# Graph and expert kernel: aggregation moved to the step's end, counts moved behind the gate's transposes, first linear layer's half moved between the second layer's blocks

## The diff under test

In the gate's steps TensorE runs layer A two groups ahead, at the end of the step between layer C's two chunks, behind the gate's logits. The logits come behind layer C's first chunk and the turned transposes instead of ahead of them. The counts of the group before come behind the gate's transposes, which stand between layer E's blocks; the first half of layer B stands between layer D's blocks 1 and 2. ScalarE and VectorE are reordered to go with this: layer A's high and low parts lead the step, the slot arithmetic moves behind layer D's last block, and layer norm 1's application is cut in two.

```diff
 # ScalarE, step
+                if not first and not last:
+                    layer_a(i + 1)
                 layer_d(i, 0)
                 layer_d(i, 1)
-                if not last:
+                if first:
                     layer_a(i + 1)
 ...
+                if i + 2 < NG:
+                    ln1_apply(i + 2, range(GB // 2))
                 if 0 <= i - 1 < THIRDS:
                     gate_second(i - 1)
-                if i + 2 < NG:
-                    ln1_apply(i + 2)
 ...
                 layer_e(i)
+                if i + 2 < NG:
+                    ln1_apply(i + 2, range(GB // 2, GB))
 # VectorE, step
+                if not first and not last:
+                    layer_a(i + 1)
                 if not first:
                     residual(g)
-                if slots:
-                    prob_sum(g - 1)
 ...
-                if slots:
-                    prob_inverse(g - 1)
-                    slot_first(g - 1)
 ...
-                if slots:
-                    slot_second(g - 1)
                 layer_d(i, 1)
 ...
-                if slots:
-                    slot_third(g - 1)
-                if not last:
+                if first:
                     layer_a(i + 1)
-                if first:
                     rest_of_start()
                 if slots:
-                    slot_last(g - 1)
+                    prob_sum(g - 1)
+                    prob_inverse(g - 1)
 ...
+                if not first:
+                    layer_d(i, 3)
+                if slots:
+                    slot_first(g - 1)
                 if thirds:
                     gate_rest(g)
-                if not first:
-                    layer_d(i, 3)
+                if slots:
+                    slot_second(g - 1)
 ...
+                if slots:
+                    slot_third(g - 1)
                 if thirds:
                     gate_third(g)
+                if slots:
+                    slot_last(g - 1)
+                if thirds:
                     route_logits(g)
 # TensorE, step
                     nc.tensor.transpose(ps_s[:, 0:E * FC], b1_in[:, :], ...).then_inc(b1_done, 1)
-                if not last:
                     layer_a(i + 1)
+                elif not last:
+                    layer_b(i + 1, range(GB // 2))
                 layer_d(i, 2)
                 layer_d(i, 3)
 ...
                 else:
-                    layer_b(i + 1, range(GB // 2))
-                    if not first:
+                    if first:
+                        layer_b(i + 1, range(GB // 2))
+                    layer_b(i + 1, range(GB // 2, GB))
+                    if i - 1 == THIRDS:
                         gate_t(i - 1)
-                    layer_b(i + 1, range(GB // 2, GB))
                     layer_e(i, range(1))
+                    if 0 <= i - 1 < THIRDS:
+                        gate_t(i - 1)
+                    if 0 <= i - 2 < THIRDS:
+                        gate_counts(i - 2)
+                    layer_e(i, range(1, 2))
                     if i - 1 == THIRDS:
                         gate_logits(i - 1)
-                    layer_e(i, range(1, J2))
+                    layer_e(i, range(2, J2))
                     if i - 1 == THIRDS:
                         gate_counts(i - 1)
+                    layer_c(i + 1, range(J1 - 1))
+                    layer_e_turned(i)
                     if 0 <= i - 1 < THIRDS:
                         gate_logits(i - 1)
-                    layer_c(i + 1, range(J1 - 1))
-                    layer_e_turned(i)
+                    if i + 2 < NG:
+                        if first:
+                            pe.wait_ge(ax_h_set, 2)
+                            pe.wait_ge(ax_l_set, 2)
+                        else:
+                            pe.wait_ge(rest_set, i)
+                        layer_a(i + 2)
                     layer_c(i + 1, range(J1 - 1, J1))
-                    if 0 <= i - 1 < THIRDS:
-                        gate_counts(i - 1)
```

More of the change, by code:

```diff
@@ L548, in gate_exp, with ln1_apply @@
                 nc.scalar.activation(expo[:, :, :], below[:, :, :], ACT.Exp).then_inc(expo_set, 1)
-            def ln1_apply(g):
+            def ln1_apply(g, graphs):
                 act.wait_ge(a_done, g)
                 act.wait_ge(shift1_set, g - 1)
-                for j in range(GB):
+                for j in graphs:
                     nc.scalar.activation(xn[:, j, :], xin[g % 2][:, j, :], ACT.Identity, bias=shift1[:, j:j + 1],
@@ L609, in step @@
                     load_x(i + 3)
+                if not first and not last:
+                    layer_a(i + 1)
                 layer_d(i, 0)
                 layer_d(i, 1)
-                if not last:
+                if first:
                     layer_a(i + 1)
-                if first:
                     act.wait_ge(gw3_in, 16)
                     high(gw3_h[:, :, :], gw3[:, :, :], w_high)
+                elif not last:
+                    layer_b(i + 1, range(1))
                 layer_d(i, 2)
                 layer_d(i, 3)
+                if first:
+                    layer_b(i + 1, range(1))
                 if not last:
-                    layer_b(i + 1, range(1))
+                    layer_b(i + 1, range(1, 2))
                 if not first:
                     gate_t(i - 1)
-                if not last:
-                    layer_b(i + 1, range(1, 2))
+                if i + 2 < NG:
+                    ln1_apply(i + 2, range(GB // 2))
                 if 0 <= i - 1 < THIRDS:
                     gate_second(i - 1)
-                if i + 2 < NG:
-                    ln1_apply(i + 2)
                 if i - 1 >= THIRDS and not last:
```

## The program it belongs to

```python
def _slconv(x, adj, S, W):                     # S is adj as well: the weighting is adj * adj
    support = einsum('bnf,fh->bnh', x, W)
    return einsum('nm,bmh->bnh', adj * S, support)
...
h = relu(_slconv(layernorm(x), adj, adj, W1))  # 128 -> 256
h = relu(_slconv(h, adj, adj, W2))             # 256 -> 512
x = x + _slconv(h, adj, adj, W3)               # 512 -> 128;  x: 64 graphs x 128 nodes x 128
...
logits = layernorm(x) @ gate_w + gate_b        # top-1 gate over 8 experts
idx = argmax(softmax(logits)); prb = its probability
pos = place of the token in its expert's queue; kept = pos < C
hmid = relu(buf @ w1[e] + b1[e]); ybuf = hmid @ w2[e] + b2[e]
x = x + nan_to_num(ybuf[idx, pos] * prb * kept)
```

## Where the time went without the edit

| quantity | value |
|---|---|
| time, median of 3 runs | 396.81 us (396.48 to 396.84) |
| profiled execution, its own time | 397.04 us |
| its span in the profile | 395.3 us |
| TensorE matmul (PE) busy | 384.6 us, 97% |
| VectorE (DVE) busy | 312.1 us, 79% |
| ScalarE (ACT) busy | 260.6 us, 66% |
| GpSimd (POOL) busy | 180.8 us, 46% |
| granted TensorE clock, mean | 0.993 |

### One profiled run, no edit

How to read it: one execution, slowest core, us unless ns; L and a number is a source line. 1 busy time by engine, 2 the same in 40 slices (tenths; PEclk the granted TensorE clock), 3 DMA queues, 4 the chain that set the end, 5 groups by cost and what they waited for, 6 DMA issues and landing times. The chain is left out here.

```text
span 395.3 us, 7766 instructions
## 1 busy us (share of the span) xinstructions
PE 384.6 (97%) x2653; PEld 338.2 (86%) x2653; DVE 312.1 (79%) x1171; ACT 260.6 (66%) x554; POOL 180.8 (46%) x192
## 2 busy tenths in 40 slices
PE   8999999999999999999999999999999999999991
PEld 7788888888888888888888888999899999989890
DVE  4777977988988987987987967889787767677774
ACT  3566476576576566567567544567798888888761
POOL 2221245345345335335335251357777475566465
PEclk9999999999999999999999999999999999999997
DMA  7691524414414423222211206105312132311001
GB/s 232 227 352 55 162 80 134 134 55 135 133 61 128 136 63 126 82 64 64 80 34 51 58 18 168 34 12 141 109 48 68 29 87 62 94 57 34 4 13 44
DMA packets 50200, 36.27 MB, mean 92 GB/s; under 512 B 4644, under 2 KB 44554, under 8 KB 50160
## 3 DMA queue, kind: packets, MB, share of 16 engines
q1 hardware_dynamic: 39216, 25.98, 22.3%
q0 software_dynamic: 4608, 6.64, 5.3%
q10 hardware_dynamic: 6336, 3.15, 2.7%
HBM read 19.52 MB, written 19.17 MB: 98 GB/s over the span
## 5 line engine op out<-in xcount | busy, mean ns | idle before, releaser
L474 POOL DMA_INDIRECT out<-y,res_row x80 | 80.5, 1006 | 44.0 <-issue 28.9
L431 POOL DMA_INDIRECT slots<-row,slot_no x64 | 64.6, 1010 | 38.5 <-DVE slot_no L921 17.6
L523 ACT ACTIVATE h_h<-bank 128x512 fp32r<-128x512 f32 x64 | 38.3, 599 | 59.9 <-PE bank L1195 59.9
L1407 PE MATMUL bank<-w_sb,hid 128*128 128x128 f32 x640 | 76.1, 276 | 0.2
L1407 PEld LDWEIGHTS bank<-w_sb,hid 128*128 128x128 f32 x640 | 73.6, 192 | 0.7 <-ACT hid L601 0.5
L601 ACT ACTIVATE hid<-bank,b_t 128x512 f32<-128x512 f32 (+1 forms) x100 | 55.8, 603 | 19.0 <-PE bank L1195 19.0
L1191 PE MATMUL bank<-ah_h,gw_h 128*128 128x512 f32 x128 | 53.6, 419 | 0.1
L438 POOL TENSOR_TENSOR row<-ve,minus_half 128x4 f32<-128x4 f32 x16 | 16.4, 1022 | 75.4 <-DVE ve L798 75.4
L1195 PE MATMUL bank<-ah_l,gw_h 128*128 128x512 f32 x128 | 50.6, 396 | 0.0
L1192 PE MATMUL bank<-ah_h,gw_l 128*128 128x512 f32 x128 | 50.5, 395 | 0.0
L757 DVE SCALAR_TENSOR_TENSOR h_l<-bank,h_h 128x512 fp32r<-128x512 f32 x64 | 43.5, 682 | 1.3 <-ACT h_h L523 1.2
(11 more groups left out here) (154 smaller groups left out, 902.0 us busy)
## 6 DMA issues: line engine op xcount, KB each, us to landing
slots<-no_row SPq DMA_DIRECT2D x4, 1320.0 KB, 8.4
row<-in_x SPq DMA_DIRECT2D x16, 256.0 KB, 3.1
out<-row SPq DMA_DIRECT2D x16, 256.0 KB, 2.4
taken<-slots SPq DMA_DIRECT2D x15, 264.0 KB, 3.0
xin<-in_x ACTq DMA_DIRECT2D x12, 256.0 KB, 2.7
w_in<-in_L_ffn_w SPq DMA_DIRECT2D x8, 256.0 KB, 3.5
w_sb<-in_L_ffn_w SPq DMA_DIRECT2D x8, 256.0 KB, 3.8
taken<-slots SPq DMA_DIRECT2D x10, 132.0 KB, 3.2
```

The costliest lines, as they stand in the source:

```text
L431: nc.gpsimd.indirect_dma_start(out=slots, out_offset=bass.IndirectOffsetOnAxis(slot_no[g % ROWS][:, j:j + 1], 0), in_=row[g % ROWS][:, j, ...
L474: nc.gpsimd.indirect_dma_start(out=out_rows, out_offset=bass.IndirectOffsetOnAxis(res_row[n % YR][:, t:t + 1], 0), in_=y[n % YR][:, t, :], ...
L523: nc.scalar.activation(h2_h[:, k, :], ps_d[k % 2][:, :], ACT.Relu).then_inc(h2_h_set, 1)
L1407: op = mm(dst, hid[:, k, t * P:(t + 1) * P], w2_sb[:, e, k, :], start=k == 0 and t == 2 * half and col == 0, stop=k == FC - 1 and t == 2 * ...
```

## Timing with the edit

The edit cost 4.1% of the run time.

| quantity | before | after |
|---|---|---|
| time, median | 396.82 us (396.48 to 397.05, 4 runs) | 413.25 us (411.84 to 413.5, 4 runs) |
| ratio of the times | | 1.0408 (95% interval 1.0395 to 1.0422) |
| span of the profiled execution | 395.3 us | 411.5 us |
| mean granted TensorE clock in it | 0.993 | 0.987 |

What follows compares the result with a forecast made beforehand. TensorE, hardly waiting, was taken to bound the steps. Stalls of about 0.9 us in each of 13 steps, 11 to 12 us, less 1 us gained, were given as about 406.5 us, between 399 and 410.

Steps and rivals of the forecast that it cites:

- 11 to 12 us of stalls: Gate steps: TensorE stalls about 0.9 us a step at layer D's first low products or third block, over 13 steps.
- the gain of 1 us: Gate steps: TensorE changes from float32 to float32r twice instead of three times a step; 0.08 us a change, 1.0 us over 13.
- VectorE's work between the logits and layer D's third block: Gate step: layer A's low part joins VectorE's stretch; 1.3 or 1.4 us against 0.46 of slack, TensorE stalls about 0.9 us.
- TensorE's path there gets 0.8 us shorter: Logits to layer D's third block: TensorE loses 1.41 us and counts of about 0.1, gains 0.72 us of layer B.
- a slack of 0.46 us: Before the change: VectorE ends layer D's first low part at 148.47; the third block, needing that bank, starts at 148.93.

Runs made afterwards that it cites:

- the run with three edits: Against the kernel after: layer norm 1's statistics out of the routing chain, group 12's counts and slots back, ScalarE's expert-weight rounding behind layer D's second block; 402.52 us.

## Review

### Why the prediction was wrong in size: the steps as forecast, the hand-over left out

The forecast was 406.5 us, within 399 to 410; the measured time is 413.25 us against 396.82 before. The direction was right, and so was the mechanism in the gate steps. The sum stopped at the gate steps and put everything behind them at nothing, and that is the step that failed: the hand-over to the experts grew by 5.1 us. Two smaller things were off as well. The sum's own terms, 11 to 12 us of stalls less 1 us gained, make 10 to 11 us and so 406.8 to 407.8, not 406.5; and the gain of 1 us did not come.

**The main cause, as forecast: VectorE's work between the logits and layer D's third block.** The prediction said that TensorE's path there gets 0.8 us shorter (logits behind layer C's first chunk and the transposes, counts gone, half of layer B added) while VectorE takes on layer A's low part, against a slack of 0.46 us, so that TensorE stalls about 0.9 us a step. The trace after shows 0.87 us: 0.63 at layer D's first block, where the low part of layer C (`ah_l`) is not ready, and 0.24 at its third, where the low part of layer D's first block (`h_l`) is not, with the slower restarts counted. From the logits' reduction to the end of that `h_l` VectorE took 6.23 us before and 6.66 after. A gate step went from 14.76 to 15.63 us. The fifteen steps together cost 12.2 us of the 16.2 us by which the span grew.

That it is VectorE's work on the stretch, not the place of one operation, was shown by three runs. With layer C's low part made ahead of the routing's tail, its wait vanished and one of 0.52 us for the last aggregation's low part (`u_l`) came in its place: 413.18 us, no change. With layer norm 1's statistics moved out of the stretch into VectorE's idle time, and nothing else, the time was 407.95 us; four steps fell by 0.66 us and eight by 0.22, where ScalarE's rounding of an expert's weights, ahead of layer A's high part, became the next limit. With that rounding moved as well, and group 12's slots, all those steps but one took 14.96 us, 0.2 us above the kernel before; the wait at layer D's third block is what is left. So TensorE's new order by itself costs the steps nothing beyond this wait that these runs show.

The Trainium skill, "TensorE: Matmul & The Clock Gate", section "Architectural detail: the array is 16× 32×32, not 1× 128×128", says "ACT/DVE are strict FIFO". The first of these runs agrees: the operation moved forward on VectorE pushed the ones that it passed back, as the wait of 0.52 us that came for `u_l` shows.

**The gain, as forecast in kind, but spent at once.** One change from float32 to float32r products a step fewer was put at 0.08 us; the pause of 0.09 us behind layer A (0.32 instead of 0.23) is indeed gone. But whichever float32 products stand behind the bfloat16 logits are slow in both traces: layer A, which now stands there, takes 0.97 us from its first start to that of layer C's second chunk, where it took 0.81 before, while layer C's first chunk, which stood there before, went from 0.97 to 0.89. So 0.87 of waits, 0.16 more, 0.08 and 0.09 less make 0.86 us, against the 0.87 us by which the step grew; the other pieces of the step differ by less than 0.1 us each and nearly cancel.

**What was left out: the hand-over to the experts.** The prediction counted 13 steps and nothing behind them. But the change also moves each group's counts and slots (the places of its rows in the experts' queues, to which GpSimd then scatters the rows) to late in the next step. Within the steps no compute engine is seen waiting for these scatters. For group 12, the last whose gate uses bfloat16 products, it means that the first scatter starts 14.3 us ahead of layer E's last product (240.72 against 255.01) instead of 18.0 us (225.53 against 243.55), and that group 13's scatters queue behind it on GpSimd. Group 13's slot numbers come 11.3 us ahead of that product in both kernels, but its first scatter starts 2.2 us behind them instead of 1.1. So the load of the first expert block is issued 3.0 us ahead of layer E's last product (251.98) instead of 4.2. It then takes 4.1 us to VectorE's use of it, where it took 2.8 at most before; no run shows why. Together TensorE's next product starts 2.3 us behind that last one instead of 0.2. Behind that gap the granted clock fell to 0.51, and the time from layer E's last product to the last aggregation was 10.37 us instead of 5.31. Of the 6.7 us between the forecast 9.7 us and the measured 16.4 us these are 5.1. Another 2.5 us are the steps, 12.2 us where the forecast came to 9.7: steps 2 to 13 cost 10.5 us, as the gain was spent, and steps 1, 14 and 15 another 1.7. The stretches ahead of and behind these took back 1.0 us.

With group 12's counts and slots alone put back the time was 410.30 us, 3.0 us less (2.4 by the ratios to the kernel before), and the stretch from layer E's last product to the last aggregation 6.44 us; the load still took 4.1 us there. With the gap filled by products whose result nobody uses, the clock stayed at 1.00 and the stretch took 7.83 us, but the whole 412.69 us, which is no clear gain; in its trace VectorE waited 1.3 us for a later load, and the start of the kernel took 0.6 us more. So the late slots are shown to cost 2.4 to 3 us; that the gap makes the clock fall is shown; how much of it remains in the total is not settled. With the statistics, the rounding and group 12's slots all moved, the kernel took 402.52 us: two thirds of the 16.4 us came back while TensorE's new order stayed, but for group 12's counts. Of the 5.6 us by which its span is still longer than before, the steps are 3.9, the hand-over is 2.7, and the stretches ahead of and behind these give back 1.0.

The Trainium skill, "TensorE: Matmul & The Clock Gate", section "What's actually happening", names 1.2 GHz and 2.4 GHz as the two states of this gate. The trace agrees: the mean of 0.51 in the 6.7 us behind the gap is the lower one.

### What to carry to other kernels

When products are reordered on an engine that hardly waits, measure for each wait how much work its partner has between the same two points, and compare the two sums; moving one operation forward inside such a stretch only hands its wait to the next. Look then at what the new order delays once: a result that is needed every step may have a step's time to spare, and the last one of its kind none, because another stage starts on it. Work that fills the partner's idle time elsewhere (four statistics operations, 5.3 us) was worth more here than a better order inside the full stretch (nothing).

### What the runs showed of the hardware

The granted clock fell to its lower level behind short gaps in an otherwise dense stream: behind 2.3 us from product to product in the kernel after (0.51 over the next 6.7 us), behind 2.6 us where layer C's low part was made earlier (0.75 over 6.7 us) and where the statistics were moved (0.74 over 6.45 us), and behind 1.55 us in the run with three edits (0.74 over 6.6 us). Behind 1.4 us in the run with group 12's slots put back it did not (1.00 over 5.6 us). These are means, and the longer gap is not the one with the lower mean.

Single operations on VectorE filled the pauses of a dependent chain at little cost: the routing's small operations follow each other every 0.22 us when alone (with the statistics moved out), and with a statistics operation of 0.28 us between each two of them (the kernel after) the pair took 0.29 us. So the four sums and the rest added 0.65 us to the chain and not the 1.7 us of their durations.
